# Reordering the last three attention pairs and the last four token tiles, with quantising split between ScalarE and VectorE

### Which function is being tuned?

```python
qkv = (x @ W_qkv + b_qkv).reshape(b, s, 3, H, D).transpose(2, 0, 3, 1, 4)
q = _layernorm(qkv[0], q_gamma, q_beta); k = _layernorm(qkv[1], k_gamma, k_beta)
scores = einsum('bhqd,bhkd->bhqk', q, k) / sqrt(D)      # masked: col > row or row - col >= 512
out = (softmax(scores) @ v).transpose(0, 2, 1, 3).reshape(b, s, e) @ W_out + b_out
x = layernorm(x + out)
x_norm = x * rsqrt(mean(x * x) + 1e-6)
scale = 127.0 / clip(max(abs(x_norm)), 1e-5, None)
x_q = clip(round(x_norm * scale), -128, 127) / scale
x = layernorm(x + einsum('bsd,od->bso', x_q, w_int8 * weight_scale) + bias)
```

### Which lines change?

- Steps 29 to 31 (LATE and after): TensorE's program is written out in another order, both ffn halves standing ahead of the step's first PV products in steps 30 and 31; for tiles 10 and 11 the second ffn half goes to bank d1. VectorE's `attn_out` of the pair before stands ahead of quantising.
- Tiles 12 to 15: one instruction on ScalarE computes x * scale + MAGIC for a whole tile into `lnv`, and one on VectorE subtracts MAGIC. The second norm of the tiles 11 to 14 is an ACTIVATE on ScalarE with a shift that VectorE computes (`shift2_tail`). The orders of all engines in this part are new, and the projection of tile 15 goes to d1 and d0.

```diff
+LATE = NP - 3
+LATE_FFN = (NT - 6, NT - 5)
+TAIL_NORMS = (11, 12, 13, 14)
+POOL_NORMS = ()
...
+        def ffn_bank(t, hf):
+            return d1 if t in LATE_FFN and hf else d0
+        def tail_bank(t, hf):
+            return half(sc[(t - TAIL - 1) % 2], hf) if TAIL < t < TAIL + 3 else [d1, d0][hf]
...
             def ffn(t, hf):
-                take("d0")
+                bank = "d1" if t in LATE_FFN and hf else "d0"
+                take(bank)
                 e.wait_ge(s_tr[t % 2], 16 * (t // 2 + 1))
                 if t == 0:
                     e.wait_ge(s_w8, 16)
                 for k in range(8):
-                    m = e.matmul(d0, q8T[t % 2][:, k * 128:(k + 1) * 128], half(wf[:, k], hf),
+                    m = e.matmul(ffn_bank(t, hf), q8T[t % 2][:, k * 128:(k + 1) * 128], half(wf[:, k], hf),
                                  start=(k == 0), stop=(k == 7))
                 m.then_inc(s_ffn, 1)
-                free["d0"] = (s_y, 2 * t + hf + 1)
+                free[bank] = (s_y, 2 * t + hf + 1)
...
+            s = LATE
+            scores(s, 0)
+            scores(s, 1)
+            pv(s - 1, 3)
+            pv(s - 1, 4)
+            scores(s, 2)
+            ffn(ffn_tile(s), 0)
+            guard(NP - 1)
+            scores(s, 3)
+            pv(s, 0)
+            pv(s, 1)
+            scores(s, 4)
+            ffn(ffn_tile(s), 1)
+            e.wait_ge(s_cr, NP)
+            shift(NP - 1)
+            pv(s, 2)
+            for s in range(LATE + 1, NP):
+                scores(s, 0)
+                scores(s, 1)
+                pv(s - 1, 3)
+                pv(s - 1, 4)
+                scores(s, 2)
+                ffn(ffn_tile(s), 0)
+                scores(s, 3)
+                ffn(ffn_tile(s), 1)
+                pv(s, 0)
+                pv(s, 1)
+                scores(s, 4)
+                pv(s, 2)
...
+            def proj_tail(t):
+                if t == TAIL + 3:
+                    e.wait_ge(s_h, 2 * TAIL + 2)
+                for hf in range(2):
+                    proj_part(tail_bank(t, hf), t, hf, range(8))
+            def ffn_tail(t):
                 e.wait_ge(s_q8e2, t - TAIL + 1)
+                e.wait_ge(s_h if t < TAIL + 2 else s_y, 2 * (t + 1 if t < TAIL + 2 else t - 2) + 2)
                 for hf in range(2):
                     for k in range(8):
-                        m = e.matmul(half(bank, hf), q8T[t % 2][:, k * 128:(k + 1) * 128],
+                        m = e.matmul(half(sc[t % 2], hf), q8T[t % 2][:, k * 128:(k + 1) * 128],
                                      half(wf[:, k], hf), start=(k == 0), stop=(k == 7))
                     m.then_inc(s_ffn, 1)
 
-            def transposes_tail(t, bank):
...
+            proj_tail(TAIL + 1)
+            proj_tail(TAIL + 2)
+            proj_tail(TAIL + 3)
+            transposes_tail(TAIL)
+            ffn_tail(TAIL)
+            transposes_tail(TAIL + 1)
+            ffn_tail(TAIL + 1)
+            transposes_tail(TAIL + 2)
+            ffn_tail(TAIL + 2)
+            transposes_tail(TAIL + 3)
+            ffn_tail(TAIL + 3)
...
-                mark(e.tensor_scalar(out=L[:, 20:21], in0=L[:, 19:20], scalar1=L[:, 16:17],
-                                     scalar2=127.0, op0=ALU.mult, op1=ALU.mult))
+                m = e.tensor_scalar(out=L[:, 20:21], in0=L[:, 19:20], scalar1=L[:, 16:17],
+                                    scalar2=127.0, op0=ALU.mult, op1=ALU.mult)
+                if t < TAIL:
+                    mark(m)
+                else:
+                    m.then_inc(s_qs, 1)
...
                 if s + 4 < 8:
                     centre(s + 4)
+                if s >= LATE:
+                    attn_out(s - 1)
                 if tc is not None:
                     abs_max(tc)
...
                     v_evict(*vu)
-                if s > 8:
+                if 8 < s < LATE:
                     attn_out(s - 1)
...
             def quant_tail(t):
-                abs_max(t)
-                quant_scales(t)
-                quantise(t, 0)
-                quantise(t, 1)
+                if t >= TAIL + 2:
+                    e.wait_ge(s_q8T, t - TAIL - 1)
+                else:
+                    e.wait_ge(s_tr[t % 2], 16 * (t // 2))
+                e.wait_ge(s_qm, t - TAIL + 1)
+                e.tensor_scalar(out=q8[t % 2], in0=lnv, scalar1=MAGIC, scalar2=None,
+                                op0=ALU.subtract).then_inc(s_q8, 1)
+            def shift2_tail(t):
+                L = stats[t % 4]
+                e.wait_ge(s_r3, t + 1)
+                e.tensor_scalar(out=L[:, 23:24], in0=L[:, 12:13], scalar1=L[:, 14:15],
+                                scalar2=-1.0, op0=ALU.mult, op1=ALU.mult).then_inc(s_mr2, 1)
 
             attn_out(NP - 1)
-            e.wait_ge(s_xb, TAIL + 1)
-            for hf in range(2):
-                h = half(xh[TAIL % 4], hf)
-                e.wait_ge(s_proj, 2 * TAIL + hf + 1)
-                e.tensor_add(h, [d1, d0][hf], h).then_inc(s_h, 1)
-            e.wait_ge(s_h, 2 * TAIL + 2)
+            h_tail(TAIL)
+            shift2_tail(TAIL - 1)
             statistics(TAIL, s_mv)
-            h_tail(TAIL + 1, sc[0])
             first_norm(TAIL)
+            h_tail(TAIL + 1)
             statistics(TAIL + 1, s_mv)
+            abs_max(TAIL)
+            first_norm(TAIL + 1)
+            quant_scales(TAIL)
+            h_tail(TAIL + 2)
             quant_tail(TAIL)
-            h_tail(TAIL + 2, sc[1])
-            first_norm(TAIL + 1)
             statistics(TAIL + 2, s_mv)
+            abs_max(TAIL + 1)
+            first_norm(TAIL + 2)
+            quant_scales(TAIL + 1)
+            abs_max(TAIL + 2)
+            h_tail(TAIL + 3)
             quant_tail(TAIL + 1)
-            h_tail(TAIL + 3, sc[0])
-            first_norm(TAIL + 2)
             statistics(TAIL + 3, s_mv)
-            y_tail(TAIL, sc[1])
             first_norm(TAIL + 3)
+            y_tail(TAIL)
+            quant_scales(TAIL + 2)
+            statistics(TAIL, s_mv2)
             quant_tail(TAIL + 2)
-            y_tail(TAIL + 1, sc[0])
+            abs_max(TAIL + 3)
+            shift2_tail(TAIL)
+            y_tail(TAIL + 1)
+            quant_scales(TAIL + 3)
+            statistics(TAIL + 1, s_mv2)
             quant_tail(TAIL + 3)
-            y_tail(TAIL + 2, sc[1])
-            y_tail(TAIL + 3, sc[0])
+            shift2_tail(TAIL + 1)
+            y_tail(TAIL + 2)
+            statistics(TAIL + 2, s_mv2)
+            shift2_tail(TAIL + 2)
+            y_tail(TAIL + 3)
+            statistics(TAIL + 3, s_mv2)
             second_norm(TAIL + 3)
...
+            def quant_tail(t):
+                e.wait_ge(s_qs, t - TAIL + 1)
+                if t > TAIL:
+                    e.wait_ge(s_q8, t)
+                e.activation(out=lnv, in_=xh[t % 4], func=AF.Identity, bias=magic,
+                             scale=stats[t % 4][:, 20:21]).then_inc(s_qm, 1)
+            def norm2_tail(t):
+                L, y = stats[t % 4], xh[t % 4]
+                e.wait_ge(s_mr2, TAIL_NORMS.index(t) + 1)
+                e.activation(out=y, in_=y, func=AF.Identity, bias=L[:, 23:24], scale=L[:, 14:15]
+                             ).then_inc(s_n2, 1)
 
             denominators(NP - 1)
             rstd2(TAIL - 1)
-            for t in [TAIL, TAIL + 1]:
-                rstd1(t)
-                first_norm(t)
-                rms(t)
-            q8T_tail(TAIL, ov[0])
+            norm2_tail(TAIL - 1)
+            rstd1(TAIL)
+            first_norm(TAIL)
+            rms(TAIL)
+            rstd1(TAIL + 1)
+            first_norm(TAIL + 1)
+            rms(TAIL + 1)
+            quant_tail(TAIL)
             rstd1(TAIL + 2)
             first_norm(TAIL + 2)
+            q8T_tail(TAIL)
+            quant_tail(TAIL + 1)
             rms(TAIL + 2)
-            q8T_tail(TAIL + 1, ov[1])
             rstd1(TAIL + 3)
+            first_norm(TAIL + 3)
+            q8T_tail(TAIL + 1)
+            rms(TAIL + 3)
+            quant_tail(TAIL + 2)
             rstd2(TAIL)
-            first_norm(TAIL + 3)
-            rms(TAIL + 3)
-            q8T_tail(TAIL + 2, ov[0])
+            q8T_tail(TAIL + 2)
+            norm2_tail(TAIL)
+            quant_tail(TAIL + 3)
             rstd2(TAIL + 1)
-            q8T_tail(TAIL + 3, ov[1])
+            q8T_tail(TAIL + 3)
+            norm2_tail(TAIL + 1)
             rstd2(TAIL + 2)
+            norm2_tail(TAIL + 2)
             rstd2(TAIL + 3)
...
             bias_tail(TAIL)
-            norm_tail(TAIL - 1)
             bias_tail(TAIL + 1)
             bias_tail(TAIL + 2)
             bias_tail(TAIL + 3)
             x1_tail(TAIL)
             x1_tail(TAIL + 1)
-            norm_tail(TAIL)
             x1_tail(TAIL + 2)
-            norm_tail(TAIL + 1)
             x1_tail(TAIL + 3)
-            norm_tail(TAIL + 2)
```

(91 more changed lines are left out.)

### What did one profiled run look like?

The page is one execution under the profiler, slowest core; times in us unless marked ns, Lnnn a source line. Parts: engine busy times, 40 slices in busy tenths (PEclk is TensorE's granted clock), DMA queues, the critical chain, the costliest instruction groups (busy, mean ns, idle before and its releaser), DMA issues.

```text
span 605.0 us, 9828 instructions; the slowest of 8 cores (595.1 to 605.0 us)
## 1 busy us (share of the span) xinstructions
PE 468.6 (77%) x2546; PEld 203.7 (34%) x2546; DVE 432.2 (71%) x736; ACT 353.0 (58%) x517; POOL 393.6 (65%) x429
## 2 busy tenths in 40 slices
PE   0367677788789979889989888899899785778563
PEld 0112232333334434334434333344344332233221
DVE  0435787854556899887766998877668888656885
ACT  0132465666576867757767777777677677463231
POOL 3335687756486787776767877666767876456454
PEclk9969998899999999999999999999999999799788
DMA  8666821879000000442220000231110002232002
GB/s 168 150 118 118 161 71 69 129 220 168 7 1 2 1 18 18 42 111 93 71 72 0 18 20 0 20 123 69 71 36 1 18 18 20 76 116 104 2 35 104
DMA packets 22148, 40.25 MB, mean 67 GB/s; under 512 B 13648, under 2 KB 15952, under 8 KB 20304
## 3 DMA queue, kind: packets, MB, share of 16 engines
q1 hardware_dynamic: 18864, 28.63, 15.4%
q0 software_dynamic: 3232, 11.01, 12.9%
HBM read 39.11 MB, written 8.39 MB: 79 GB/s over the span
## 4 chain that ended last, share of the span: by engine, by line
PE 43%; DVE 22%; issue 16%; ACT 11%; POOL 5%; DMA 2%; DVEq 1%; ACTq 0%; SPq 0%; POOLq 0%
PE d L293 16%; PE d L329 6%; PE ov L384 5%; PE d L350 5%; PE d L339 5%; DVE qtmp L639 3%; ACT zbq L811 3%; PE sc L365 2%; DVE qa L581 2%; DMA xh<-wqk 2%; DVE stats L612 2%; POOL wqk_s L944 2%; POOL bd L985 2%; PE sc L444 2%; DVE vt L572 2%
## 5 line engine op out<-in xcount | busy, mean ns | idle before, releaser
L959 POOL TENSOR_TENSOR pT<-pT,cb_s 128x256 bf16<-128x256 bf16 x176 | 146.8, 843 | 80.4 <-ACT pT L827 80.3
L827 ACT ACTIVATE pT<-sc 128x1024 bf16<-128x1024 f32 x136 | 138.0, 1017 | 70.9 <-PE sc L365 70.2
L293 PE MATMUL d<-xT,wqk_s 128*128 128x512 bf16 x512 | 132.2, 405 | 33.8 <-ACT zbq L811 17.7
L384 PE MATMUL ov<-pT,vt 128*128 128x512 bf16 (+1 forms) x448 | 79.8, 301 | 10.8 <-DVE qa L581 9.7
L293 PEld LDWEIGHTS d<-xT,wqk_s 128*128 128x128 bf16 x512 | 47.6, 101 | 103.5 <-issue 63.0
L938 POOL TENSOR_TENSOR sqq<-zbq 128x512 bf16<-128x512 bf16 x32 | 41.2, 1286 | 53.4 <-ACT zbq L811 53.4
L329 PE MATMUL d<-wv_s,xT 128*128 128x512 bf16 x256 | 62.1, 386 | 10.2 <-ACT zbk L811 6.6
L985 POOL TENSOR_SCALAR bd<-kT,hv 128x63 bf16<-128x63 bf16 (+1 forms) x128 | 65.5, 526 | 1.5 <-DVE kT L537 1.5
L572 DVE CAST vt<-d 128x512 bf16<-128x512 f32 x32 | 22.0, 688 | 55.9 <-PE d L329 55.7
L384 PEld LDWEIGHTS ov<-pT,vt 128*128 128x128 bf16 x448 | 42.1, 98 | 54.7 <-issue 19.2
L339 PE MATMUL d<-wo_s,qa 128*128 128x512 bf16 x192 | 45.4, 379 | 17.4 <-DVE vt L572 7.0
(11 more groups left out here) (93 smaller groups left out, 724.9 us busy)
## 6 DMA issues: line engine op xcount, KB each, us to landing
xh<-wqk SPq DMA_DIRECT2D x8, 1024.0 KB, 6.2
xh<-x SPq DMA_DIRECT2D x16, 512.0 KB, 3.3
out<-xh SPq DMA_DIRECT2D x16, 512.0 KB, 2.6
xT<-xT POOLq DMA_DIRECT2D x4, 1024.0 KB, 17.5
wv_s<-wv POOLq DMA_DIRECT2D x2, 1024.0 KB, 15.8
wo_s<-wo POOLq DMA_DIRECT2D x1, 2048.0 KB, 18.9
wf_s<-w POOLq DMA_DIRECT2D x1, 2048.0 KB, 17.4
bo_s<-bo POOLq DMA_DIRECT2D x1, 256.0 KB, 5.6
```

The lines of the kernel that those rows point to most:

```text
L293: m = e.matmul(d0, wqk[:, c, k, i * 128:(i + 1) * 128], xT[g % 2][:, k, :], start=(k == 0), stop=(k == 7))
L384: m = e.matmul(ov[h][:, q0 * 128:(q0 + nq) * 128], vt[:, slot, c, 64 * h:64 * h + 128], pT[k % 4][:, h * 512 + col:h * 512 + col + nq * 12 ...
L827: e.activation(out=pT[k % 4], in_=sc[k % 2], func=AF.Exp).then_inc(s_exp, 1)
L959: return e.tensor_mul(both(t, c0, c1), both(t, c0, c1), mb)
```

### How fast was the old version?

| | |
|---|---|
| time, median of 3 (lowest, highest) | 607.18 us (606.72, 607.23) |
| the profiled execution | 606.79 us, span of its slowest core 605.0 us |
| busy, share of the span | TensorE 77%, VectorE 71%, GpSimd 65%, ScalarE 58% |
| chain that ended last, by engine | TensorE 43%, VectorE 22%, issue 16%, ScalarE 11%, GpSimd 5% |
| 550.0 to 605.0 us: the last four tiles | VectorE's first sum of a tile starts at 551.36 us, its last instruction at 601.19 us |

### What did the forecast say?

Steps 30 and 31 were taken as bound by the wait for d0, step 29 and the last tiles by VectorE; about 4 us plus about 5.5 us give 9.5 us, from 607.2 to 597.5 us, range 592 to 602.5.

### What happened to the run time?

The kernel now needs 1.5% less time.

| | before | after |
|---|---|---|
| median | 607.2 us (606.72 to 607.52, 4 runs) | 598.23 us (597.13 to 598.67, 4 runs) |
| ratio | | 0.985, 95% interval 0.9833 to 0.9867 |
| profiled execution | 606.79 us, span of its slowest core 605.0 us | 597.93 us, 596.4 us |

That is about 9.1 us less (8.1 to 10.1). A few executions of any kernel here come out longer at a lower granted clock on one die, and ratios leave those out. Lines of the changed kernel carry other numbers: ffn in the loop L369 (was L350), ffn of the last tiles L502 (was L444), its sum L817 (was L756), `attn_out` L631 (was L581).

What follows compares the result with a forecast made beforehand.

Steps and rivals of the forecast that it cites:

- The main cause: Last four tiles: VectorE almost without gaps; four quantising instructions per tile, about 2.3 us, become one of about 0.85 us.
- The sum of the last tiles: Tiles 12 to 15: the last store moves by about 5.5 us.
- The ffn sum of tile 12: Last tiles: starts near 573.5 instead of 575.1 us, its product still taking 6.07 us after a pause.
- all three: Ffn sums of tiles 13 to 15: 4 to 6 us earlier, as quantising tiles 14 and 15 no longer delays them.
- The late steps: Steps 29 to 31: about 4 us less, mostly by ending the second ffn half's wait for d0.
- steps 29 and 30: Step 29, VectorE's work permuted: perhaps 0.5 us; step 30, second ffn half no longer waiting for d0: about 1.9 us.
- step 31: Second ffn half in d1 ahead of the PV products fills TensorE's wait for the attention output: about 1.9 us.
- The way to the other side: Last tiles: ScalarE's fixed order and slow ffn products cost time, late steps win nothing: 609 us; slower 0.04.
- the ffn products of all four tiles at the slow level: Last tiles, part of the slower case: pauses slow all four products, 2.5 us more for each of two.
- Both terms of the forecast: About 4 us for steps 29 to 31 and about 5.5 us for the last four tiles, together 9.5 us.

### Why was the prediction right?

**The main cause, and it held.** The kernel took 598.23 us where 597.5 were forecast, a ratio of 0.985 (0.9833 to 0.9867). The larger part comes from the last four tiles: quantising one tile took four half-tile instructions of VectorE, 0.49 and 0.43 us each; it takes one of 0.69 us (2.27 us for the first tile) behind one of 1.24 us on ScalarE. With all of the change kept but quantising put back on VectorE, the kernel took 606.12 us, ratio 0.9975: 7.6 of the 9.1 us were gone. With the late steps alone changed the kernel took 604.33 us, ratio 0.9943, 3.5 us less.

**The split needs the order.** The split put into the old kernel alone made the last tiles only 0.9 us shorter (mean of the 8 cores, 52.6 to 51.8), since VectorE waited 1.44 to 1.50 us for ScalarE at each tile. The new order and second norms without the split made them 1.8 us longer (54.4), of which about 1.7 us are the slower last product told of below. Together they made them 4.7 us shorter. The new order has a sum, statistics or another tile's maximum to do while ScalarE multiplies. Second norms on ScalarE against GpSimd were not tried by themselves. They may be a part of it: while GpSimd did them, one quantising instruction of tile 14 took 1.36 us instead of 0.49 and one of tile 15 took 1.07 instead of 0.43, on all eight cores, and the sum of the forecast has no term for that.

**The sum of the last tiles, forecast as 5.5 us, was 4.7 us; its parts were laid out differently.** The ffn sum of tile 12 was to come 1.6 us earlier and came 1.1 us later, counted from the last attention output. Three things were mis-sized. The first whole-tile subtraction took 2.27 us, not 0.85, beside a bias addition of GpSimd that ran at the same time; the others took 0.69 us. And VectorE stood idle 0.98 us ahead of it, because ScalarE had a norm and a root to do first. The transposes of tile 12 so began 0.9 us later than before. Then ScalarE's copy of the transposed tile stood behind the root and the norm of tile 14, whose statistics come late in the new order, and began 3.2 us after the transposes had ended, where it had been 2.4 (means of the 8 cores):

```profile
563.48 0.20 ACT L924 ACTIVATE stats<-stats 128x1 f32<-128x1 f32 x1
564.34 1.24 ACT L930 ACTIVATE xh<-xh,stats 128x1024 f32<-128x1024 f32 x1 [0.65 <-DVE stats L653]
565.48 0.99 ACT L991 COPY q8T<-ov 128x1024 bf16<-128x1024 bf16 x1
```

The sum of tile 13 then came 1.6 us earlier than before, those of tiles 14 and 15 4.7 us earlier. The forecast had 4 to 6 us for all three, which was right for two.

**The late steps, forecast as 4 us, were 2.7 us in the trace (44.15 to 41.49, mean of 8 cores).** The mechanism was right: the second ffn half no longer waits for VectorE to empty the PSUM bank d0, and the PV products behind it wait 0.30 us or nothing where they waited 1.54. Whether the second bank, the order or the earlier attention output does it was not tried apart. The size was off. From one second half to the next it is 9.2 us instead of 10.6, 1.4 us less where 1.9 were forecast, since waits for an exponential and a mask (0.46 and 0.36 us) have come in. Counted from one attention output to the next, steps 29 and 30 gave 2.0 us where 0.5 and 1.9 were forecast, and step 31 gave 0.6 us (10.58 to 9.96) where 1.9 were. There the forecast had taken every step to repeat alike. Behind step 31 stands the first projection of tile 12 in d1, which the second ffn half had just been moved to; TensorE waits 1.37 us for VectorE to empty it, with the last PV products of the attention behind. With these PV products put ahead of that projection, the step took 8.7 us instead of 10.0. That this is worth anything in the whole time was not shown (ratio 0.9847 against 0.985).

**The way to the other side came in part.** The strongest way to a slower kernel that the forecast named had ScalarE's copy of a transposed tile late behind another tile's norm, which happened for tile 12 as said above, and the ffn products of all four tiles at the slow level, which did not: the first took 5.26 us, the next three 3.61 us each, where before two of four took 6.07 and 6.20 us. This was a consequence, not the cause: in the kernel before with 39 matmuls added whose results nobody reads, the products of tiles 12 and 14 took 3.61 us as well, and the time rose to 609.52 us, ratio 1.0027. The sum of tile 12 stood behind VectorE's own work and came no earlier. The clock matters in another place: where TensorE is the limit at the end, a late quantising costs twice. With quantising back on VectorE, TensorE waited 0.9 to 1.5 us for the last tile, and its last product took 5.30 instead of 3.61 us on all eight cores; this is why that run lost 6.5 us in the last tiles and not the 3.5 to 4.5 that VectorE's instructions explain.

**Why a good total.** Both terms of the forecast were too large: 4 us for the late steps and 5.5 for the last tiles, where the means over the cores give 2.7 and 4.7 and the slowest cores 3.1 and 5.0. The traces give 7.4 us for the two parts, where 9.5 were forecast; the measured times fell by 9.1 (8.1 to 10.1). The time follows the slowest of eight cores, and the cores differ by several us ahead of the changed steps. Each run differed from the kernel before by somewhat more than its traced parts do. Where the rest lies is not shown. The total was thus nearer than the terms were, and that is luck.

### What carries over to other kernels?

Where an engine is the limit in a pipeline's last stages, moving half of an operation to an idle engine paid here only where the order gave the first engine other work for as long as the second took; the chain of waits before and after says whether it does. When a pattern of steps is rewritten, look at what follows the last one: a buffer newly used by the pattern may be the one that the next stage begins with. And before a slow product is called the cause, look whether anybody waited for it.

### What did the runs show of the hardware?

- A VectorE subtraction of 128x1024 from 32-bit values in SBUF took 0.69 us alone and 2.27 us (2.07 to 2.63 on the eight cores) beside a GpSimd addition of 128x1024, which ran from 558.83 to 560.95 us while the subtraction began at 559.23. GpSimd's own line shows no delay:

```profile
558.83 2.12 POOL L1096 TENSOR_TENSOR xh<-xh,bo_s 128x1024 f32<-128x1024 f32 x1 [11.13 <-DMA xh<-x]
```

  The end at 561.50 is the addition's end and about 0.55 us. The Trainium skill (SBUF — State Buffer, "SBUF: two separate sides") states that VectorE (in some instructions, `tensor_scalar` among them) and GpSimd share a port pair as an exclusive lock, held for a whole instruction, and that the loser is blocked. The trace agrees: the delay is not a slowdown in proportion, the subtraction did its work after the addition had ended.

  The hold does not cover the whole recorded span of a GpSimd instruction. In the kernel before, half-tile instructions that began in the first 2.4 us or so of the second norm's 3.78 us ran at full speed (0.49 us at 580.54, 0.43 at 581.13), and one that began at 581.66 ended 0.28 us after the norm. In the old kernel with the split alone, the subtraction of tile 15 took its 0.69 us, and the norm beside it took 4.24 us instead of 3.78, on all eight cores: there GpSimd was the one that lost.

- TensorE's granted clock stood at its full level of 2.4 GHz in the changed kernel from 572.1 to 588.7 us, with waits of 1.4 to 1.6 us ahead of each product and eight transposes between. With one further wait of 0.91 to 1.47 us ahead of the transposes (quantising back on VectorE) the product behind took 5.30 us on all eight cores, at a mean granted clock of 0.69, so that part of it ran at 1.2 GHz. With one of 1.11 us (added matmuls) it took 5.30 us on three cores and 3.61 us on the other five, so the length of the last wait does not decide it alone. The Trainium skill (TensorE: Matmul & The Clock Gate, "Part 1: The HAM clock gate") states that the clock has two levels and falls after idling; the trace agrees, and shows a fall after waits as short as these when they follow one another. Making TensorE busier at one place moved its pause, and with it the slow product, to another: with the added matmuls the product of tile 12 went from 6.07 to 3.61 us and that of tile 13 from 3.61 to 5.08 us or more.
